# Later loads, 2 KB rows, another split of the feed-forward work, and multiplications of zeros around two scales

## What was changed

The host stores x with the 4 tiles of a chunk side by side in each partition's row, and the output likewise, so that a row of a transfer is 2 KB and not 512 bytes. Loads of x and of the context from chunk 3 on are issued one at a time after the mask placements of a turn. In the feed-forward part ScalarE scales token chunk 1, and GpSimd both scales and casts token chunks 2 to 7; GpSimd does the same for hidden unit 4, VectorE scales unit 1 as well as unit 0, and VectorE's roundings and residual additions stand in a new order. TensorE multiplies zeros at seven more places.

```diff
...
-    BY_DVE = 2
-    H_SCALER = ("dve",) + 3 * ("act",) + ("pool",) + 5 * ("act",)
+    H_SCALER = ("dve", "dve", "act", "act", "pool") + 5 * ("act",)
...
-        x_tiles = x.rearrange("(t p) d -> p t d", p=P)
-        out_tiles = out.rearrange("(t p) d -> p t d", p=P)
+        x_tiles = x.rearrange("(c p t) d -> p c t d", p=P, t=TPC)
+        out_tiles = out.rearrange("(c p t) d -> p c t d", p=P, t=TPC)
...
+        def rounded(u):
+
+            return sum(H_SCALER[v] != "pool" for v in range(u + 1))
+
...
-                sp.dma_start(tiles_of(res, c), tiles_of(x_tiles, c)).then_inc(x_loaded[c], 16)
+                sp.dma_start(tiles_of(res, c), x_tiles[:, c, :, :]).then_inc(x_loaded[c], 16)
...
-            for c in range(2, 4):
-                load_x(c)
-                load_c(c)
+            load_x(2)
...
-            for c in range(4, NCH):
-                load_x(c)
-                load_c(c)
-            sp.dma_start(late_sb[:, :], late).then_inc(late_loaded, 16)
+            load_c(2)
+            load_x(3)
             for i in range(NH):
                 n, c = roped_in(i)
                 if c < NCH:
                     place(n, c)
+                later = (i + 7) // 2 if i % 2 else (i + 6) // 2
+                if later < NCH:
+                    if i % 2:
+                        load_x(later)
+                    else:
+                        load_c(later)
+                elif i == 9:
+                    sp.dma_start(late_sb[:, :], late).then_inc(late_loaded, 16)
             for u in range(len(UNITS)):
                 sp.wait_ge(y_ready, u + 1)
-                sp.dma_start(unit_tiles(out_tiles, u), unit_tiles(res, u)).then_inc(y_stored, 16)
+                c, first, count = UNITS[u]
+                sp.dma_start(out_tiles[:, c, first:first + count, :], unit_tiles(res, u)).then_inc(y_stored, 16)
...
+                        warm(1, 3)
...
+            warm(1, 3)
             turn_att_last(0, 5)
             turn_att_last(1, 1)
+            warm(1, 3)
             combine_last(0, 7)
             combine_last(1, 2)
             turn_xn2(NCH - 2)
-
+            warm(2, 3)
             turn_xn2(NCH - 1)
+            warm(6, 3)
...
-                pe.wait_ge(q_dve, first + count)
+                pe.wait_ge(q_dve, min(first + count, 2))
+                wait(pe, q_pool, first + count - 2)
...
+            pe.wait_ge(h_ready, 14)
+            warm(7, 1)
             pe.wait_ge(h_ready, len(UP))
             pe.wait_ge(b2_step, 7)
             for u in range(4):
                 add_b2(u)
+            warm(2, 7)
...
-                pe.wait_ge(hq_ready, u + 1)
+                if H_SCALER[u] == "pool":
+                    pe.wait_ge(hq_pool, MC)
+                else:
+                    pe.wait_ge(hq_ready, rounded(u))
...
+            act.wait_ge(scale_step, NH + 2)
+            nc.scalar.activation(x_int[:, 1, :], flat_tiles(xn2, 1), ACT.Copy, scale=inv_x[:, 0:1]).then_inc(z_act, 1)
...
-                wait(act, hq_ready, u - 3)
+                if u > 3:
+                    act.wait_ge(hq_ready, rounded(u - 4))
...
-            def scale_x(c):
+            def quantize_x(c):
                 pool.wait_ge(xnT_copied, c + 1)
                 nc.gpsimd.tensor_scalar(x_int[:, c, :], flat_tiles(xn2, c), inv_x[:, 0:1], 0.0, ALU.mult,
                                         ALU.add).then_inc(z_pool, 1)
+                pool.wait_ge(z_pool, c - 1)
+                nc.gpsimd.tensor_scalar(xqT[:, c, :], x_int[:, c, :], 1.0, 0.0, ALU.mult, ALU.add).then_inc(q_pool, 1)
             pool.wait_ge(scale_step, NH + 2)
-            for c in range(BY_DVE, NCH):
-                scale_x(c)
-
-            def scale_h(u):
+            pool.wait_ge(q_dve, 1)
+            for c in range(2, NCH):
+                quantize_x(c)
+
+            def quantize_h(u):
                 c = UNITS[u][0]
-                pool.wait_ge(hq_ready, u - 3)
                 for m in range(MC):
-                    nc.gpsimd.tensor_scalar(h_int[:, u % 4, m, unit_tokens(u)], hidden[:, m, c, unit_tokens(u)], inv_h[:, 0:1],
-                                            0.0, ALU.mult, ALU.add).then_inc(zh_pool, 1)
+                    nc.gpsimd.tensor_scalar(x_int[:, m, :], hidden[:, m, c, :], inv_h[:, 0:1], 0.0, ALU.mult,
+                                            ALU.add).then_inc(zh_pool, 1)
+                pool.wait_ge(o_psum, u - 3)
+                for m in range(MC):
+                    pool.wait_ge(zh_pool, m + 1)
+                    nc.gpsimd.tensor_scalar(hq[u % 4][:, m, :], x_int[:, m, :], 1.0, 0.0, ALU.mult, ALU.add).then_inc(hq_pool, 1)
             pool.wait_ge(h_scaled, 1)
             for u in range(len(UNITS)):
                 if H_SCALER[u] == "pool":
-                    scale_h(u)
+                    quantize_h(u)
...
-            def round_x(c):
-                if c < BY_DVE:
-                    dve.wait_ge(xnT_copied, c + 1)
-                    nc.vector.tensor_scalar(x_int[:, c, :], flat_tiles(xn2, c), inv_x[:, 0:1], None, ALU.mult).then_inc(z_dve, 1)
-                    dve.wait_ge(z_dve, c + 1)
-                else:
-                    dve.wait_ge(z_pool, c - BY_DVE + 1)
-                nc.vector.tensor_copy(xqT[:, c, :], x_int[:, c, :]).then_inc(q_dve, 1)
+            dve.wait_ge(xnT_copied, 1)
+            nc.vector.tensor_scalar(x_int[:, 0, :], flat_tiles(xn2, 0), inv_x[:, 0:1], None, ALU.mult).then_inc(z_dve, 1)
+            dve.wait_ge(z_dve, 1)
+            nc.vector.tensor_copy(xqT[:, 0, :], x_int[:, 0, :]).then_inc(q_dve, 1)
+            dve.wait_ge(z_act, 1)
+            nc.vector.tensor_copy(xqT[:, 1, :], x_int[:, 1, :]).then_inc(q_dve, 1)
...
-            for c in range(4):
-                round_x(c)
             for k in range(len(UP)):
                 largest_h(k)
-                if k + 4 < NCH:
-                    round_x(k + 4)
...
-                elif H_SCALER[u] == "pool":
-                    dve.wait_ge(zh_pool, MC * mine)
...
+            scale_h(1)
+            round_h(1)
             dve.wait_ge(h_step, 2)
-            for u in range(1, len(UNITS)):
-                if H_SCALER[u] == "dve":
-                    scale_h(u)
-                round_h(u)
-                if u > 1:
-                    finish(u - 2)
-            finish(len(UNITS) - 2)
-            finish(len(UNITS) - 1)
+            round_h(2)
+            finish(0)
+            round_h(3)
+            finish(1)
+            finish(2)
+            round_h(5)
+            finish(3)
+            round_h(6)
+            finish(4)
+            finish(5)
+            round_h(7)
+            finish(6)
+            round_h(8)
+            round_h(9)
+            finish(7)
+            finish(8)
+            finish(9)
...
-        "x": x.reshape(-1, P),
+        "x": x.reshape(-1, TPC, P, P).transpose(0, 2, 1, 3).reshape(-1, P),
...
-    return r.results[0]["out_0"].reshape(shape)
+    return r.results[0]["out_0"].reshape(-1, P, TPC, P).transpose(0, 2, 1, 3).reshape(shape)
...
```

More of the change, by code:

```diff
@@ L176, in build @@
         extremes_found = sem("extremes_found")
-        last_xn2_ready, xnT_psum, xnT_copied, z_dve, z_pool, q_dve = (
-            sem("last_xn2_ready"), sem("xnT_psum"), sem("xnT_copied"), sem("z_dve"), sem("z_pool"), sem("q_dve"))
+        last_xn2_ready, xnT_psum, xnT_copied, z_dve, z_act, z_pool, q_dve, q_pool = (
+            sem("last_xn2_ready"), sem("xnT_psum"), sem("xnT_copied"), sem("z_dve"), sem("z_act"), sem("z_pool"),
+            sem("q_dve"), sem("q_pool"))
         h_psum, h_ready, hmax_part = sem("h_psum"), sem("h_ready"), sem("hmax_part")
@@ L183, in build @@
         zh_pool = sem("zh_pool")
-        zh_dve, zh_act, hq_ready, o_psum, y_ready, y_stored = (
-            sem("zh_dve"), sem("zh_act"), sem("hq_ready"), sem("o_psum"), sem("y_ready"), sem("y_stored"))
-        x_tiles = x.rearrange("(t p) d -> p t d", p=P)
-        out_tiles = out.rearrange("(t p) d -> p t d", p=P)
+        zh_dve, zh_act, hq_ready, hq_pool, o_psum, y_ready, y_stored = (
+            sem("zh_dve"), sem("zh_act"), sem("hq_ready"), sem("hq_pool"), sem("o_psum"), sem("y_ready"), sem("y_stored"))
+        x_tiles = x.rearrange("(c p t) d -> p c t d", p=P, t=TPC)
+        out_tiles = out.rearrange("(c p t) d -> p c t d", p=P, t=TPC)
         block = ctx.enter_context(nc.Block())
```

## The program it belongs to

```python
def _quant_per_tensor(x):
    scale = jnp.maximum(jnp.max(jnp.abs(x)), MIN_RANGE) / QP
    return (_ste_round(x / scale), scale)

def _qlinear(x2d, w, b):
    xq, sx = _quant_per_tensor(x2d)
    wq, sw = _quant_per_tensor(w)
    out = jnp.matmul(xq, wq.T) + b[None, :]
    return out * (sw * sx)
...
    h = _qlinear(x.reshape(-1, D), w1, b1)
    h = jax.nn.gelu(h, approximate=False)
    o = _qlinear(h, w2, b2)
...
x = x + _L0_xattn_ref(_layernorm(x, axis=-1), ctx_1024, ctx_1024, ...)
x = x + _L0_ffn_ref(_layernorm(x, axis=-1), ...)
```

## Baseline

| what | value |
|---|---|
| time, median of 3 runs | 196.92 us (196.53 to 196.93) |
| the profiled execution's own time, and its span | 197.2 us, 195.4 us |
| mean granted TensorE clock | 0.914 |
| TensorE matmuls / VectorE / ScalarE / GpSimd, busy | 163.3 / 165.2 / 129.6 / 93.7 us |
| chain that ended last, shares | TensorE 46%, VectorE 32%, issue 9%, ScalarE 8%, DMA 2% |

### One profiled run, no edit

How to read it: one execution, slowest core, us unless ns; L and a number is a source line. 1 busy time by engine, 2 the same in 40 slices (tenths; PEclk the granted TensorE clock), 3 DMA queues, 4 the chain that set the end, 5 groups by cost and what they waited for, 6 DMA issues and landing times.

```text
span 195.4 us, 8257 instructions
## 1 busy us (share of the span) xinstructions
PE 163.3 (84%) x3482; PEld 112.8 (58%) x3483; DVE 165.2 (85%) x426; ACT 129.6 (66%) x194; POOL 93.7 (48%) x151
## 2 busy tenths in 40 slices
PE   7678959999999999999899999998986385348990
PEld 2235635876777677587577676786764121014880
DVE  4999870798899899999987989999887999986892
ACT  8459844466947758658568646756366599947970
POOL 3281990556875876676686464525051810005100
PEclk9999995899999999999999999999996579965597
DMA  5933881010110110101101101000000000000266
GB/s 175 304 99 96 243 303 54 3 57 31 33 57 7 56 43 17 57 18 42 57 17 44 59 3 57 32 34 3 3 3 2 0 0 0 3 0 0 84 174 175
DMA packets 12885, 11.95 MB, mean 61 GB/s; under 512 B 1392, under 2 KB 9584, under 8 KB 12848
## 3 DMA queue, kind: packets, MB, share of 16 engines
q1 hardware_dynamic: 12848, 11.42, 18.2%
HBM read 5.51 MB, written 2.10 MB: 39 GB/s over the span
## 4 chain that ended last, share of the span: by engine, by line
PE 46%; DVE 32%; issue 9%; ACT 8%; DMA 2%; ACTq 1%; POOL 1%; DVEq 0%
DVE hmax L1057 9%; PE banks L373 8%; PE banks L340 8%; PE banks L327 7%; PE banks L288 6%; DVE nmx L839 6%; ACT xn L681 4%; PE banks L391 3%; PE banks L307 3%; PE banks L385 3%; PE banks L359 2%; DVE stats L796 2%; DMA res<-in_x 2%; PE banks L296 1%; DVE res L1095 1%
## 5 line engine op out<-in xcount | busy, mean ns | idle before, releaser
L839 DVE TENSOR_REDUCE nmx<-banks 128x16 f32<-128x1024 f32 x32 | 37.7, 1219 | 6.9 <-PE banks L327 6.9
L632 ACT ACTIVATE hidden<-banks 128x1024 f32<-128x1024 f32 x32 | 31.0, 1021 | 11.6 <-PE banks L359 11.6
L373 PEld LDWEIGHTS banks<-v_blk,hidden 128*64 128x64 f32 x960 | 29.2, 138 | 5.8 <-issue 5.8
L373 PE MATMUL banks<-v_blk,hidden 128*64 128x18 f32 x960 | 30.7, 212 | 0.0
L340 PE MATMUL banks<-hidden,rows_k 32*64 32x128 f32 x1024 | 23.5, 285 | 5.3 <-issue 2.3
L340 PEld LDWEIGHTS banks<-hidden,rows_k 32*64 32x64 f32 x1024 | 15.6, 133 | 9.5 <-issue 7.6
L327 PE MATMUL banks<-hidden,rows_q 32*64 32x256 f32 x512 | 18.0, 386 | 1.6 <-DVE rows_q L822 1.2
L664 ACT ACTIVATE hidden<-banks,b1s,s 128x1024 f32<-128x1024 f32 (+1 forms) x17 | 18.1, 1183 | 1.9 <-remote 1.2
L628 ACT ACTIVATE mT<-banks 128x128 bf16<-128x128 f32 x16 | 4.4, 277 | 22.4 <-PE banks L351 22.4
L1057 DVE TENSOR_REDUCE hmax<-hidden 128x1 f32<-128x1024 f32 (+1 forms) x17 | 18.5, 1147 | 0.4 <-ACT hidden L664 0.4
L721 POOL TENSOR_TENSOR by_sink<-turnedk,early_sb 128x512 f32<-128x512 f32 x8 | 10.2, 1273 | 14.9 <-ACT turnedk L566 14.9
(11 more groups left out here) (141 smaller groups left out, 357.7 us busy)
## 6 DMA issues: line engine op xcount, KB each, us to landing
res<-in_x SPq DMA_DIRECT2D x8, 256.0 KB, 6.4
hidden<-in_ctxT SPq DMA_DIRECT2D x8, 256.0 KB, 6.6
hidden<-rows_q SPq DMA_DIRECT2D x30, 64.0 KB, 2.3
hidden<-rows_k SPq DMA_DIRECT2D x28, 64.0 KB, 2.4
out<-res SPq DMA_DIRECT2D x6, 256.0 KB, 2.6
late_sb<-in_late SPq DMA_DIRECT2D x1, 578.0 KB, 8.6
out<-res SPq DMA_DIRECT2D x4, 128.0 KB, 2.2
mid_sb<-in_mid SPq DMA_DIRECT2D x1, 384.5 KB, 6.5
```

Source lines behind the costliest of these rows:

```text
L373: mm = nc.tensor.matmul(bank[6][e * SEQ:(e + 1) * SEQ, (t * PAIRS + j) * VC:(t * PAIRS + j + 1) * VC], probs[i % 2][:, j // 2, j % 2, t, e ...
L632: nc.scalar.activation(probs[i % 2][:, g:g + 2, :, :, :, :].rearrange("p g s t e q -> p (g s t e q)"), scores[:, g:g + 2, :].rearrange("p ...
L839: nc.vector.tensor_reduce(nmx[i % 2][:, g:g + 2, :].rearrange("p g x -> p (g x)"), scores[:, g:g + 2, :].rearrange("p g (x k) -> p (g x) k ...
```

## Measured

Faster: a run takes 4.4% less time than it did.

The changed kernel takes 188.38 us (median of four runs, 187.18 to 189.16) where the kernel before takes 196.93 us in the same comparison (four runs, 196.53 to 197.37): a ratio of 0.956 with a 95% interval of 0.950 to 0.962. The profiled execution is the fastest of the four (187.18 us, span 185.4 us), so the trace shows a gain of 10.0 us of span where the medians show 8.55 us.

A forecast was written before the change was run, and what follows sets the result against it. Bounds: attention on TensorE and VectorE, first scale to last maximum, then down projection on ScalarE. Terms -4.5 - 0.5 - 1.0 - 0.9 - 0.4 - 0.4 - 0.8 = -8.5 us gave 188.4 us, range 186.3 to 191.8.

The forecast's parts named there:

- main step: Attention turn 1: spreading the early loads over the turns removes a TensorE pause, taken for a delayed instruction fetch; -4.5 us.
- The rival that the pause only moves on: Attention loop: pause moves to a later turn, each mask placement behind a load; part of slower case, about 198.5 us, 0.03.
- A first mask that comes earlier, and shorter packet lists: Loads and masks: shorter lists of packets and an earlier first mask together give -0.5 us.
- First scale: Feed-forward start: zeros holding up the clock give about 1 us, ScalarE taking one multiplication before the second rounding -0.9 us.
- Maxima and second scale: Feed-forward: VectorE loses later roundings between its maxima, -0.4 us; second scale gains by the same clock, -0.4 us.
- Down projection: Last stage: ScalarE gives one half unit to VectorE, -0.8 us, a little lost to GpSimd's longer work on its unit.

## Looking back

### Why the prediction was right

The forecast was 188.4 us, 8.5 us less than before, and 188.38 us were measured. Its main step was right, and the main cause is shown: the loads that stood in a heap ahead of the attention turns held up a fetch of TensorE's instructions. With the order of the loads changed alone, the kernel took 192.5 us where the kernel before took 197.35 us, 4.85 us less, and turn 1 (the second of the 16 attention turns, from the start of its row maximum to that of the next) fell from 12.77 to 7.91 us; with the whole change it takes 7.67 us.

- **The pause and what follows it.** In the kernel before, TensorE stood 2.29 us within a group of 32 matmuls that wait for nothing. A packet of its instructions started 11.2 us after the one before it there, and 7.9 us after it in the changed kernel. That TensorE had run out of instructions is shown by the place: this pause, and one provoked in a later turn by an added heap of loads, stand 4,096 instructions apart, 16 blocks of 256. What holds the late fetch back among the data, its request or its packet, stays open. The clock that TensorE was granted then fell to 1.2 GHz, half of 2.4 (0.50 from 30 to 34 us, behind the pause): equal groups took 1.16 us there and 0.69 us in the changed kernel. The forecast put 4.5 us on this and the turn gave back 5.10 us. The Trainium skill, "Runtime: NRT & Kernel Launch", section "Instruction fetch mechanics", says that instructions come in blocks of 16 KiB through a DMA queue of the sequencer's own, mostly hidden; the trace agrees with the size (28 packets, 0.46 MB) and shows a case in which it is not hidden, with the pause of 2.29 us.
- **Not the size of the rows.** With 2 KB rows alone turn 1 still took 12.39 us, with a pause of 1.90 us; that was one trace, and one of the four runs was 2.4 us faster than the next without a trace to say why. And a heap of ten loads added to the changed kernel in turn 10, into memory that nothing reads, made turns 11 and 12 about 1 us longer each, one by a pause of 0.67 us within a group behind a block of instructions that came 3.5 us late, the other by a wait of 0.97 us for the DMA that places rotated rows. Together that is 1.97 us, under half of what the early heap cost: the pause was shorter, and the clock stayed at full there.
- **The rival that the pause only moves on.** The forecast feared it, with a load ahead of each placement of rotated rows. It would have shown in the later turns. They took 7.67 to 7.86 us in both kernels: one load per turn after the placements fits.
- **A first mask that comes earlier, and shorter packet lists, -0.5 us.** The first half gave nothing: turn 0 took 8.09 and 8.10 us. The start was 0.48 us shorter in this one trace, but four other kernels with 2 KB rows needed 15.59 to 15.80 us to the first row maximum, against 15.84 and 15.91 us in two with 512 bytes, so at most 0.3 us of it is the change's. The gain was at the other end and was under-sized: from the last addition to the end of the span 3.78 and 3.29 us with 512-byte rows, 2.39 to 3.11 us in five kernels with 2 KB rows.
- **First scale, -1.9 us** (1.0 from a clock that the added multiplications of zeros hold up, 0.9 from a scaling that ScalarE takes over). It gave 1.54 us up to the first full maximum of the hidden values. Without the added zeros this stretch was 0.64 us longer than in the changed kernel; with the zeros, but with the feed-forward work divided among the engines as before, it was 0.89 us longer. So the second term was right, and the one of the clock was over-sized. Even this is not firm: two kernels with neither zeros nor the new division, the one with later loads alone and the one with 2 KB rows alone, took 19.85 us there and not 20.16 us, so 0.31 us of the 1.54 us is not shown to come from either.
- **Maxima and second scale, -0.4 us each.** -0.41 and -0.31 us. The maxima took 17.42 or 17.43 us in all four traces with the old division of the work and 17.02 or 17.03 us in all three with the new one. The forecast put the second scale's gain on the clock alone, but it needed both changes: the stretch took 1.76 us without the zeros, 1.78 us with them and the old division, and 1.46 us with both.
- **Down projection, -0.8 us.** The trace has -0.89 us, but this part is not firm. With the old division of the work it took 14.76 or 14.77 us in all four traces. With the new one it took 13.87 us in the changed kernel, 14.49 us without the zeros and 15.20 us in the kernel with the added heap, the longer the later TensorE's clock rose again: the granted clock was 0.96 from 175 to 179 us in the first, 0.60 there in the second, 0.50 there and 0.67 from 179 to 183 us in the third. The traced run is the fastest of four, 1.2 us under the median, so the agreement of the total to 0.02 us is partly luck.

### What to carry to other kernels

When an engine stands in the middle of a group of instructions that wait for nothing, look at the instruction queue in the DMA view at that time: here data that was needed much later held up the program itself, and the same loads issued one per turn cost nothing. The price of such a pause is more than its length when TensorE's clock falls with it (2.29 us of pause, 5.10 us of turn). When several small parts add up to a forecast, compare stretch by stretch between common rows: here an end that was under-sized and a start that was over-sized cancelled.

### What the runs showed of the hardware that was not expected

- TensorE goes on some time after a late block of instructions has ended: 1.45 us in the kernel before (the packet from 26.90 to 27.95 us, the next matmul at 29.40), 1.34 us with 2 KB rows alone and 1.35 us in the kernel with the added heap.
- Zeros on TensorE don't hold the clock every time. In the kernel with the added heap the granted clock was 0.63 from 143 to 147 us, although zeros stood there as in the changed kernel (1.00): it fell near 144.1 us, behind the first of their multiplications in that stretch (at 142.98 us, 0.39 us long), the next one, at 144.19 us, took 0.63 us, and the clock was back at 147.5 us. The four runs of the changed kernel had mean clocks of 0.982, 0.973, 0.982 and 0.973 and took 187.18, 188.80, 187.96 and 189.16 us, so the lower clock goes with the longer times. Why one run keeps the clock and another doesn't stays open.
- VectorE and GpSimd slow each other down when both scale or cast. In the changed kernel VectorE's first scaling of half a unit took 0.75 us, as in the kernel before, though GpSimd's began 0.06 us after it; the second, begun while GpSimd was at work, took 1.18 us, and the cast between them 0.80 us where two took 0.89 us together before. GpSimd's four scalings of 128x512 took 1.15 us each there, and 0.70 us each on the tokens, where VectorE mostly took maxima beside them. The Trainium skill, "GPSIMD Engine Reference", section "Specifications", says that GpSimd shares its SBUF interfaces with VectorE, with contention beside some of its instructions; the trace agrees, with 1.18 against 0.75 us on VectorE and 1.15 against 0.70 us on GpSimd. The rows of the changed kernel's timeline:

```profile
169.12 0.75 DVE L1101 TENSOR_SCALAR xn<-hidden,inv_h 128x1024 int16<-128x1024 f32 x1
169.18 4.53 POOL L807 TENSOR_SCALAR x_int<-hidden,inv_h 128x512 int16<-128x512 f32 x4 [13.50 <-DVE inv_h L1096]
169.91 0.80 DVE L1111 CAST hq<-xn 128x1024 bf16<-128x1024 int16 x1
170.63 1.18 DVE L1101 TENSOR_SCALAR xn<-hidden,inv_h 128x1024 int16<-128x1024 f32 x1
```
